# A transformer block's prelude on eight cores: other pieces and order of the first transfers, activation tables loaded early, other order of the first fills

## The chip, the cores and the metric

The kernel runs on the 8 cores of one Trainium2 chip, one program with different data on each. There is no traffic between cores. The metric is device time in microseconds (us) of the slowest core; lower is better.

## The reference

A block of attention and a mixture of experts over 2048 tokens of 128 values, with scales and shifts that come from a small vector `c`:

```python
mod = (silu(c) @ wmod).reshape(1, 6, 1, -1)
sa, ca, ga, sb, cb, gb = (mod[:, n] for n in range(6))
ga = (2 * (ga >= 0) - 1) * maximum(abs(ga), 0.25)      # gb alike
h = layernorm(x) * (1 + ca) + sa
x = x + ga * attention(h, W_qkv, W_out)                # 16 heads of 64, softmax over 2048 keys
h = layernorm(x) * (1 + cb) + sb
x = x + gb * experts(h, Wg, W1, W2, W3)                # 8 experts of 256 hidden units, top 2
```

All of it is float32.

## The kernel before, in words

Each core owns 256 query tokens and reads all 2048 tokens as keys; the host rolls x so that a core's own tokens come first. Projections are folded: for a pair of heads (a *group*, 8 in all) the key weights, scaled by the modulation, are multiplied with the query weights to `qk`, and queries `q` are `qk` times the own modulated tokens. Scores are then taken against the normalised, transposed tokens `zt` directly. Float32 products are made of three matmuls on parts (`_high`, `_low`) in the type fp32r.

The work is written out by hand for each engine, with semaphores between them. There is no scheduler: each engine runs its function from top to bottom, so an instruction that waits holds up all behind it on its engine.

**SyncE (SP)** issues all transfers, in the order of lines 376 to 395: `c`, the first third of `wmod`, quarter 0 of x, half of the key weights `wk`, quarters 1 and 2, half of the query weights `wq_t`, quarter 3, the rest of `wmod`, the other halves, `wv`, `wout`. x lies in HBM as [128, 16, 128]: a partition has 8 KB in a row, of which a quarter takes 2 KB.

**The prelude** (all before the first score matmul, L1281) goes on like this:

- ScalarE (ACT): silu of `c` (L505), `c_wide` (L508); with TensorE's product the modulation `mods` (L530, L531) and from it the matrix `cmat_k` (L534) and `cmat_v` (L536, L537).
- VectorE (DVE): for each quarter of x, four tiles each: statistics (L724), means (L731), and then one Newton step on the reciprocal root. Its pieces (`chunk_roots`, L740, L745, L747, L749) are mixed with the statistics of the next quarter. L740 stands behind the wait for the next quarter's landing. L745 waits for ScalarE's estimate `rstd` from a logarithm (L541) and an exponential (L543), `chunk_root`. Then follow the shift (L798) and the normalised tiles `z_own` and `z_aug` (L769), most `z_aug` tiles on GpSimd (L435).
- TensorE (PE): it fills banks of PSUM by name, in the order of the table `START_FILLS`, whose number is the bank: `mods`, `bk_first` (key weights of the first pair, L1066), `m_first` (its `qk`, L1072), `own` (own tokens transposed, L1099), `bk0` (three more key pairs), `q0` (first queries, L1078), `z0`, `m0`, `z1` (transposed tokens of two quarters, L1111), `mods2`, and between maxima `z2`, `z3`, `q1`; `m1` last. `fill` waits until the last user of the same bank is read.
- ScalarE copies the filled banks in the same order (L518, L523, L526, L557, L564), mixed with the four `chunk_root`s, and stages the tokens once more for GpSimd (L567), which makes `zt_low` (L441), the gates and `zv_low` (L457).
- TensorE takes upper bounds of the scores (L1147) and VectorE their maxima (L812): nine before the first scores, since queries carry the negative maximum (L827).

**Behind it** come 64 steps: three score matmuls for each piece (L1281 to L1283), exponential (L638) and rounding (L643) on ScalarE, the low part `p_low` (L356) on VectorE, in steps 1 to 5 on GpSimd, and the products with the values (L1313, L1314, L1323). Fills of later groups are put into the first 25 steps; step 1 needs `q2`, step 4 `bv0`, which reads `cmat_v`. The experts end the kernel.

The change touches the transfers, the prelude's part of ScalarE and TensorE, and the table. ScalarE's part of before reads:

```python
chunk_root(0)
act.wait_ge(zeroed, 1)
key_weights(slice(0, 1), filled_by("bk_first")[:, 0:P], act_took)
chunk_root(1)
query_key_weights(slice(0, 1), filled_by("m_first")[:, 0:2 * P], act_took)
```

Of the kernel before, what the change touches and what calls it, by code (L numbers as in the profile page):

```python
# [27 lines left out]
P = 128  # L28
# [51 lines left out]
START_FILLS = {"mods": 0, "bk_first": 4, "m_first": 5, "own": 2, "bk0": 1, "q0": 7, "z0": 0, "m0": 3, "z1": 1, "mods2": 6,  # L80
               "z2": 2, "z3": 3, "q1": 6, "m1": 7}
# [9 lines left out]
def build_program():  # L91
    nc = bass.Bass("TRN2", target_bir_lowering=False)

    def dram_in(name, shape):
        return nc.dram_tensor(name, shape, F32, kind="ExternalInput").ap()

    X = dram_in("x_dram", [P, KT, P])
# [12 lines left out]
    def sb(name, shape, dt=F32, where=ctx):  # L110
        return where.enter_context(nc.sbuf_tensor(name, shape, dt))
# [4 lines left out]
    with ctx:  # L116
# [31 lines left out]
        eps = sb("eps", [P, 1])  # L148
# [226 lines left out]
        def _(sp):  # L375
            sp.dma_start(silu_c[:, 0:1], C).then_inc(c_in, 16)
            sp.dma_start(wmod[:, 0:2 * P], WMOD[:, 0:2 * P]).then_inc(wmod_in[0], 16)
            half_heads, half_groups = HEADS * DH // 2, GROUPS // 2
            wk_half = [slice(half_heads * n, half_heads * (n + 1)) for n in range(2)]
            wq_half = [slice(half_groups * n, half_groups * (n + 1)) for n in range(2)]  # L380
            sp.dma_start(x[:, 0:4, :], X[:, 0:4, :]).then_inc(x_in[0], 16)
            sp.dma_start(wk[:, wk_half[0]], WK[:, wk_half[0]]).then_inc(wk_in[0], 16)
            for n in (1, 2):
                sp.dma_start(x[:, 4 * n:4 * n + 4, :], X[:, 4 * n:4 * n + 4, :]).then_inc(x_in[n], 16)
            sp.dma_start(wq_t[:, wq_half[0], :], WQ_T[:, wq_half[0], :]).then_inc(wq_in[0], 16)
            sp.dma_start(x[:, 12:16, :], X[:, 12:16, :]).then_inc(x_in[3], 16)
            sp.dma_start(wmod[:, 2 * P:6 * P], WMOD[:, 2 * P:6 * P]).then_inc(wmod_in[1], 16)
            sp.dma_start(wk[:, wk_half[1]], WK[:, wk_half[1]]).then_inc(wk_in[1], 16)
            sp.dma_start(wq_t[:, wq_half[1], :], WQ_T[:, wq_half[1], :]).then_inc(wq_in[1], 16)
# [112 lines left out]
        def _(act):  # L502

            act.wait_ge(c_in, 16)
            act.activation(silu_c[:, 1:2], silu_c[:, 0:1], ACT.Silu).then_inc(silu_c_ok, 1)  # L505
            act.wait_ge(silu_c_ok, 1)
            act.wait_ge(consts, 1)
            act.activation(c_wide[:, :], ones[:, :], ACT.Copy, scale=silu_c[:, 1:2]).then_inc(c_wide_ok, 1)  # L508

            def filled_by(name):  # L510
                act.wait_ge(filled, start_fills.index(name) + 1)
                return start_bank(name)
# [22 lines left out]
            act.wait_ge(act_took, 1)  # L535
            act.copy(cmat_v[:, 1:P], cmat_k[:, 1:P])  # L536
            act.copy(cmat_v[:, 0:1], mods[:, 0:1]).then_inc(cmat_ok, 1)  # L537
# [11 lines left out]

            act.wait_ge(consts, CONST_EPS)  # L550
            chunk_root(0)
            act.wait_ge(zeroed, 1)
            key_weights(slice(0, 1), filled_by("bk_first")[:, 0:P], act_took)
            chunk_root(1)
            query_key_weights(slice(0, 1), filled_by("m_first")[:, 0:2 * P], act_took)
# [13 lines left out]
            turned_tokens(0)  # L569
            query_key_weights(slice(1, 2), filled_by("m0")[:, 0:2 * P], act_took)  # L570
            turned_tokens(1)
# [13 lines left out]
            start_queries(1)  # L585
            act.copy(zv_high[:, :, :], z_aug[:, :, :]).then_inc(zv_high_ok, 1)
# [457 lines left out]
        def _(pe):  # L1044
# [56 lines left out]
            scaled_weights(fill("bk0"), range(1, 4), wk, cmat_k).then_inc(filled, 1)  # L1101

# [368 lines left out]
```

## Time and profile before

| | |
|---|---|
| median of 3 runs | 303.19 us (303.09 to 303.52) |
| profiled execution, span of its slowest core | 302.2 us |
| spans of the eight cores | 297.3 to 302.2 us |
| difference of the median to that span | 0.95 us |
| TensorE busy | 272.4 us, 90% |
| VectorE busy | 220.3 us, 73% |
| ScalarE busy | 177.6 us, 59% |
| GpSimd busy | 71.7 us, 24% |

The record has the profiled execution's span alone and no separate device time of it; a run's time includes what lies around the span. A span runs from a core's first to its last instruction. Times in views are microseconds from the core's first instruction; the idle time in square brackets is that of the engine just ahead of the instruction, with the work that ended it. A matmul in float32 shows as two records where the type is not fp32r, hence "x2" for one matmul. "L541" is a line of the kernel before.

### The profile page before, as it was taken

Reading aid. Unit: us, or ns where it says so; the run is one execution under the profiler, and the core shown is the slowest. Engines: PE = TensorE matmul, PEld = TensorE weight load, DVE = VectorE, ACT = ScalarE, POOL = GpSimd, SP = SyncE. Lnnn points to the kernel's source line nnn. Section 1 sums busy time; section 2 is a strip of 40 time slices with the busy share of each in tenths; the row PEclk is TensorE's granted clock in tenths of the full one; section 3 lists DMA queues with packets and bytes.
Section 4 is the critical chain, followed back from the end, with each engine's and each line's share of the span. In section 5 each row is a group of like instructions: output and inputs, shape, how many; then the busy total and the mean of one; then the engine's idle time right before and its main releaser. Section 6 shows DMA issues by size and latency. Waiting matters only on the chain.

```text
span 302.2 us, 5015 instructions; the slowest of 8 cores (297.3 to 302.2 us)
## 1 busy us (share of the span) xinstructions
PE 272.4 (90%) x1427; PEld 229.5 (76%) x1427; DVE 220.3 (73%) x384; ACT 177.6 (59%) x226; POOL 71.7 (24%) x64
## 2 busy tenths in 40 slices
PE   1397789999999999999999949599999999999986
PEld 1275579998878888888888738378888889997666
DVE  2588965576877778868888898978888654476871
ACT  3476626556665666667566524257567677764671
POOL 5159963570000000000001999600000000000210
PEclk9999979999999999999999988979999999999999
DMA  6940000000000000000075000000000000000000
GB/s 79 301 92 3 0 0 2 0 4 0 0 2 1 0 2 1 0 2 0 0 220 201 0 0 2 0 0 0 2 1 0 4 0 2 0 2 1 0 3 18
DMA packets 3586, 7.16 MB, mean 24 GB/s; under 512 B 588, under 2 KB 1896, under 8 KB 3176
## 3 DMA queue, kind: packets, MB, share of 16 engines
q1 hardware_dynamic: 3560, 6.84, 8.4%
q8 instruction: 13, 0.21, 0.3%
q14 instruction: 13, 0.11, 0.1%
HBM read 6.69 MB, written 0.13 MB: 23 GB/s over the span
## 4 chain that ended last, share of the span: by engine, by line
PE 76%; DVE 9%; issue 8%; ACT 3%; DMA 2%; DVEq 0%; SPq 0%; POOL 0%; ACTq 0%; POOLq 0%
PE psum L1147 10%; PE psum L1282 9%; PE psum L1283 9%; PE psum L1281 9%; PE psum L1323 9%; PE psum L1313 9%; PE psum L1314 9%; DVE p_low L356 3%; DMA x<-x_dram 2%; PE psum L1221 2%; DVE max_parts L812 2%; PE psum L1078 2%; PE psum L1209 1%; PE psum L1066 1%; PE psum L1072 1%
## 5 line engine op out<-in xcount | busy, mean ns | idle before, releaser
L812 DVE TENSOR_REDUCE max_parts<-psum 128x1 f32<-128x512 f32 x128 | 86.8, 689 | 37.0 <-PE psum L1147 34.2
L638 ACT ACTIVATE probs<-psum 128x1024 f32<-128x1024 f32 x63 | 64.7, 1027 | 78.2 <-PE psum L1283 63.7
L356 DVE TENSOR_TENSOR p_low<-probs,p_high 128x1024 fp32r<-128x1024 f32 x58 | 86.5, 1492 | 10.3 <-ACT p_high L643 9.5
L643 ACT CAST p_high<-probs 128x1024 fp32r<-128x1024 f32 x63 | 66.1, 1050 | 8.8
L1281 PE MATMUL psum<-q_high,zt_high 128*128 128x512 f32 (+1 forms) x160 | 60.2, 377 | 0.0
L1282 PE MATMUL psum<-q_low,zt_high 128*128 128x512 f32 (+1 forms) x160 | 56.3, 352 | 0.0
L1283 PE MATMUL psum<-q_high,zt_low 128*128 128x512 f32 (+1 forms) x160 | 56.2, 352 | 0.0
L1147 PE MATMUL psum<-zt_high,q_high 128*128 128x512 f32 x128 | 52.1, 411 | 3.8 <-DVE max_parts L812 3.5
L1313 PE MATMUL psum<-p_high,zv_high 128*128 128x512 f32 (+1 forms) x160 | 54.6, 353 | 0.0
L1314 PE MATMUL psum<-p_high,zv_low 128*128 128x512 f32 (+1 forms) x160 | 54.4, 352 | 0.0
L1323 PE MATMUL psum<-p_low,zv_high 128*128 128x512 f32 (+1 forms) x160 | 41.3, 356 | 3.5 <-DVE p_low L356 3.5
L1314 PEld LDWEIGHTS psum<-p_high,zv_low 128*128 128x128 f32 x160 | 31.1, 194 | 4.3
L1313 PEld LDWEIGHTS psum<-p_high,zv_high 128*128 128x128 f32 x160 | 31.1, 194 | 4.0
L1323 PEld LDWEIGHTS psum<-p_low,zv_high 128*128 128x128 f32 x160 | 27.3, 194 | 8.5 <-issue 4.2
L1283 PEld LDWEIGHTS psum<-q_high,zt_low 128*128 128x128 f32 x160 | 30.5, 191 | 4.1
L1282 PEld LDWEIGHTS psum<-q_low,zt_high 128*128 128x128 f32 x160 | 30.6, 191 | 3.8
L1281 PEld LDWEIGHTS psum<-q_high,zt_high 128*128 128x128 f32 x160 | 30.7, 192 | 3.6
L1147 PEld LDWEIGHTS psum<-zt_high,q_high 128*128 128x128 f32 x128 | 24.6, 193 | 10.8 <-issue 6.8
L478 POOL TENSOR_TENSOR w<-w,gate_rows 128x2048 f32<-128x2048 f32 x1 | 5.4, 5354 | 98.8 <-DMA w<-w_dram 98.8
L498 POOL TENSOR_SCALAR up<-up,comb 128x256 f32<-128x256 f32 x6 | 2.8, 481 | 93.4 <-DVE comb L959 93.4
L356 POOL TENSOR_TENSOR p_low<-probs,p_high 128x1024 fp32r<-128x1024 f32 x5 | 12.9, 2573 | 11.5 <-ACT p_high L643 11.5
L850 DVE SCALAR_TENSOR_TENSOR y<-psum,rden,y 128x128 f32<-128x128 f32 x28 | 8.5, 346 | 2.8 <-DVE rden L841 2.8
(148 smaller groups left out, 289.0 us busy)
## 6 DMA issues: line engine op xcount, KB each, us to landing
w<-w_dram SPq DMA_DIRECT2D x3, 1024.0 KB, 11.6
x<-x_dram SPq DMA_DIRECT2D x4, 256.0 KB, 7.5
wk<-wk_dram SPq DMA_DIRECT2D x2, 256.0 KB, 7.9
wq_t<-wq_t_dram SPq DMA_DIRECT2D x2, 256.0 KB, 8.3
wv<-wv_dram SPq DMA_DIRECT2D x1, 512.0 KB, 9.8
wout_pairs<-wout_dram SPq DMA_DIRECT2D x2, 256.0 KB, 9.1
wmod<-wmod_dram SPq DMA_DIRECT2D x1, 256.0 KB, 7.5
wmod<-wmod_dram SPq DMA_DIRECT2D x1, 128.0 KB, 3.0
```

The source lines that it names most:

```text
L356: engine.tensor_tensor(p_low[:, s % SLOTS, :], probs[:, s % 2, :], p_high[:, s % SLOTS, :].bitcast(F32), ALU.subtract).then_inc(low_ok[by], 1)
L638: act.activation(probs[:, s % 2, :], psum[:, SCORE + 2 * (s % 2):SCORE + 2 * (s % 2) + 2, :] .rearrange("p a n -> p (a n)"), ACT.Exp, scal ...
L643: act.copy(p_high[:, s % SLOTS, :], probs[:, s % 2, :]).then_inc(high_ok, 1)
L812: dve.tensor_reduce(max_parts[:, g % 2, n:n + 1], aux_bank(work), AX_X, ALU.max).then_inc(aux_taken, 1)
L850: ins = dve.scalar_tensor_tensor(out=y[:, t, :], in0=blocks[:, t, 0:P], scalar=rden[:, 2 * n + t:2 * n + t + 1], in1=y[:, t, :], op0=ALU.m ...
L1147: pe.matmul(aux_bank(work), q_high[:, col:col + P], zt_high[:, BANK * c:BANK * (c + 1)], start=True, stop=True).then_inc(aux_filled, 1)
L1281: pe.matmul(bank, zt_high[:, keys], step_queries(q_high, s), start=True, stop=False)
L1282: pe.matmul(bank, zt_high[:, keys], step_queries(q_low, s), start=False, stop=False)
L1283: ins = pe.matmul(bank, zt_low[:, keys], step_queries(q_high, s), start=False, stop=True)
L1313: pe.matmul(sums(s), zv_high[:, tile, :], high, start=(first_of_sums(s) and i == 0), stop=False)
L1314: pe.matmul(sums(s), zv_low[:, tile, :], high, start=False, stop=False)
L1323: ins = pe.matmul(sums(s), zv_high[:, tile, :], low, start=False, stop=(last_of_sums(s) and i == len(parts(s)) - 1))
```

## The change

It does this:

- x lies in HBM as [4, 128, 4, 128], so that each quarter is a contiguous 256 KB; each partition's piece is 2 KB as before.
- The first transfer of key weights is 128 columns (64 KB in place of 256), the first of query weights one group (64 KB in place of 256). The order becomes x0, keys, x1, queries, x2, x3, rest of the keys (448 KB), rest of the queries (448 KB), rest of `wmod`, `wv`.
- ScalarE runs two dummy functions on one column of `ones`: a `Silu` before it waits for `c`, and a `Ln` behind `c_wide`. Each brings its table's load ahead.
- ScalarE copies `bk_first` ahead of the first `chunk_root`, `m_first` ahead of the second, and three more key pairs behind the last one and no longer between the third and the fourth. `z1` goes ahead of `m0`. The two copies to `cmat_v` go behind the second queries.
- TensorE fills `q0` ahead of `bk0`, and `z1` ahead of `m0`; `bk0` waits for the second part of the key weights, `m0` for that of the query weights. `z1` uses bank 3, `m0` and `z3` bank 1.

```diff
-START_FILLS = {"mods": 0, "bk_first": 4, "m_first": 5, "own": 2, "bk0": 1, "q0": 7, "z0": 0, "m0": 3, "z1": 1, "mods2": 6,
-               "z2": 2, "z3": 3, "q1": 6, "m1": 7}
+START_FILLS = {"mods": 0, "bk_first": 4, "m_first": 5, "own": 2, "q0": 7, "bk0": 1, "z0": 0, "z1": 3, "m0": 1, "mods2": 6,
+               "z2": 2, "z3": 1, "q1": 6, "m1": 7}
...
-            sp.dma_start(x[:, 0:4, :], X[:, 0:4, :]).then_inc(x_in[0], 16)
-            sp.dma_start(wk[:, wk_half[0]], WK[:, wk_half[0]]).then_inc(wk_in[0], 16)
-            for n in (1, 2):
-                sp.dma_start(x[:, 4 * n:4 * n + 4, :], X[:, 4 * n:4 * n + 4, :]).then_inc(x_in[n], 16)
-            sp.dma_start(wq_t[:, wq_half[0], :], WQ_T[:, wq_half[0], :]).then_inc(wq_in[0], 16)
-            sp.dma_start(x[:, 12:16, :], X[:, 12:16, :]).then_inc(x_in[3], 16)
+            wk_part = [slice(0, P), slice(P, HEADS * DH)]
+            wq_part = [slice(0, 1), slice(1, GROUPS)]
+            sp.dma_start(x[:, 0:4, :], X[0]).then_inc(x_in[0], 16)
+            sp.dma_start(wk[:, wk_part[0]], WK[:, wk_part[0]]).then_inc(wk_in[0], 16)
+            sp.dma_start(x[:, 4:8, :], X[1]).then_inc(x_in[1], 16)
+            sp.dma_start(wq_t[:, wq_part[0], :], WQ_T[:, wq_part[0], :]).then_inc(wq_in[0], 16)
+            for n in (2, 3):
+                sp.dma_start(x[:, 4 * n:4 * n + 4, :], X[n]).then_inc(x_in[n], 16)
+            sp.dma_start(wk[:, wk_part[1]], WK[:, wk_part[1]]).then_inc(wk_in[1], 16)
+            sp.dma_start(wq_t[:, wq_part[1], :], WQ_T[:, wq_part[1], :]).then_inc(wq_in[1], 16)
             sp.dma_start(wmod[:, 2 * P:6 * P], WMOD[:, 2 * P:6 * P]).then_inc(wmod_in[1], 16)
-            sp.dma_start(wk[:, wk_half[1]], WK[:, wk_half[1]]).then_inc(wk_in[1], 16)
-            sp.dma_start(wq_t[:, wq_half[1], :], WQ_T[:, wq_half[1], :]).then_inc(wq_in[1], 16)
...
+            act.wait_ge(consts, 1)
+            act.activation(warm[:, 0:1], ones[:, 0:1], ACT.Silu)
             act.wait_ge(c_in, 16)
             act.activation(silu_c[:, 1:2], silu_c[:, 0:1], ACT.Silu).then_inc(silu_c_ok, 1)
             act.wait_ge(silu_c_ok, 1)
-            act.wait_ge(consts, 1)
             act.activation(c_wide[:, :], ones[:, :], ACT.Copy, scale=silu_c[:, 1:2]).then_inc(c_wide_ok, 1)
+            act.activation(warm[:, 1:2], ones[:, 0:1], ACT.Ln)
...
+            act.wait_ge(zeroed, 1)
+            key_weights(slice(0, 1), filled_by("bk_first")[:, 0:P], act_took)
             act.wait_ge(consts, CONST_EPS)
             chunk_root(0)
-            act.wait_ge(zeroed, 1)
-            key_weights(slice(0, 1), filled_by("bk_first")[:, 0:P], act_took)
+            query_key_weights(slice(0, 1), filled_by("m_first")[:, 0:2 * P], act_took)
             chunk_root(1)
-            query_key_weights(slice(0, 1), filled_by("m_first")[:, 0:2 * P], act_took)
...
             chunk_root(2)
-            key_weights(slice(1, 4), filled_by("bk0")[:, 0:3 * P], act_took)
             start_queries(0)
             chunk_root(3)
+            key_weights(slice(1, 4), filled_by("bk0")[:, 0:3 * P], act_took)
...
+            bank = fill("bk0")
+            pe.wait_ge(wk_in[1], 16)
+            scaled_weights(bank, range(1, 4), wk, cmat_k).then_inc(filled, 1)
             pe.wait_ge(consts, 6)
             turn_tokens(0)
+            turn_tokens(1)
             bank = fill("m0")
             pe.wait_ge(act_took, act_takes.index("bk0") + 1)
+            pe.wait_ge(wq_in[1], 16)
             query_key_weights(bank, range(1, 2)).then_inc(filled, 1)
-            turn_tokens(1)
```

How the rows stand on ScalarE from the modulation to the second root, first before (L518 is the copy of key pairs, L541 and L543 logarithm and exponential, L523 the copy of `qk`):

```order
L534 ACTIVATE cmat_k<-spread,mods 128x128
L536 COPY cmat_v<-cmat_k 128x127
L537 COPY cmat_v<-mods 128x1
L541 ACTIVATE log_var<-mv,eps 128x4
L543 ACTIVATE rstd<-log_var 128x4
L518 COPY bk_pairs<-psum 64x128 x2
```

and in the changed kernel, where the same functions are L519, L539, L541 and L524:

```order
L535 ACTIVATE cmat_k<-spread,mods 128x128
L519 COPY bk_pairs<-psum 64x128 x2
L539 ACTIVATE log_var<-mv,eps 128x4
L541 ACTIVATE rstd<-log_var 128x4
L524 COPY qk<-psum 128x256
```

The key copy, and with it TensorE's matmul and the landing of the first key weights, now stands ahead of the first root; the `cmat_v` copies have left.

On ScalarE from the third root to the first staging, before:

```order
L543 ACTIVATE rstd<-log_var 128x4
L518 COPY bk_pairs<-psum 64x3x128 x2
L526 CAST q_high<-psum 128x512
L541 ACTIVATE log_var<-mv,eps 128x4
L543 ACTIVATE rstd<-log_var 128x4
L564 CAST zt_high<-psum 128x512
L523 COPY qk<-psum 128x256
L564 CAST zt_high<-psum 128x512
L567 COPY probs<-psum 128x512
```

and in the changed kernel:

```order
L541 ACTIVATE rstd<-log_var 128x4
L527 CAST q_high<-psum 128x512
L539 ACTIVATE log_var<-mv,eps 128x4
L541 ACTIVATE rstd<-log_var 128x4
L519 COPY bk_pairs<-psum 64x3x128 x2
L562 CAST zt_high<-psum 128x512 x2
L524 COPY qk<-psum 128x256
L565 COPY probs<-psum 128x512
```

The copy of three key pairs moved from ahead of the last root to between it and the first copy of turned tokens.

## Rows read from the trace of the kernel before

**Rows 1.** All cores: us from the first to the last instruction, mean granted TensorE clock
```profile
core 0: 302.2 us, clock 0.983
...
core 6: 301.5 us, clock 0.977
```

**Rows 2.** Chain that ended last, core 0: start us, us, what
```profile
1.96 7.03 DMA x<-x_dram
...
10.53 1.28 ACT L541
11.82 0.31 ACT log_var L541
...
12.52 0.16 DVE newton L745
...
27.21 0.70 DVE max_parts L812
```

**Rows 3.** Timeline of ScalarE (ACT), core 0: start us, us, instruction, idle before
```profile
3.57 1.28 ACT L505 ACT_TABLE_LOAD   x1 [3.57 <-DMA silu_c<-c_dram]
...
12.35 0.53 ACT L518 COPY bk_pairs<-psum 64x128 f32<-64x128 f32 x2
...
17.67 0.94 ACT L518 COPY bk_pairs<-psum 64x384 f32<-64x384 f32 x2
...
19.97 0.57 ACT L564 CAST zt_high<-psum 128x512 fp32r<-128x512 f32 x1
```

**Rows 4.** Timeline of VectorE (DVE), core 0, same columns
```profile
10.86 0.17 DVE L740 TENSOR_SCALAR half_var<-mv 128x4 f32<-128x4 f32 x1 [0.41 <-DMA x<-x_dram]
...
21.91 5.09 DVE L812 TENSOR_REDUCE max_parts<-psum 128x1 f32<-128x512 f32 x8
...
34.11 3.95 DVE L356 TENSOR_TENSOR p_low<-probs,p_high 128x1024 fp32r<-128x1024 f32 x1
```

**Rows 5.** Timeline of TensorE (PE), core 0
```profile
10.17 0.76 PE L1066 MATMUL psum<-cmat_k,wk 128*128 128x128 f32 x2 [3.97 <-DMA wk<-wk_dram]
...
28.80 0.47 PE L1281 MATMUL psum<-q_high,zt_high 128*128 128x256 f32 x1
...
38.91 0.47 PE L1147 MATMUL psum<-zt_high,q_high 128*128 128x512 f32 x1 [2.43 <-DVE max_parts L812]
```

**Rows 6.** Timeline of VectorE and TensorE, core 6
```profile
5.82 0.87 DVE L724 BATCH_NORM_STATS2 stats<-x 128x6 f32<-128x128 f32 x4 [2.49 <-DMA x<-x_dram]
...
11.60 0.17 DVE L740 TENSOR_SCALAR half_var<-mv 128x4 f32<-128x4 f32 x1 [4.42 <-DMA x<-x_dram]
...
11.94 0.16 DVE L745 TENSOR_TENSOR newton<-rstd 128x4 f32<-128x4 f32 x1
...
28.08 0.47 PE L1281 MATMUL psum<-q_high,zt_high 128*128 128x256 f32 x1
```

**Rows 7.** Windows, core 0: last three columns granted clock, DMA share, GB/s
```profile
4.00:7.00 3.00, 0.98 (x4) 0.93 (x4) 0.00 (x0) 2.02 (x6) 1.41 (x1) 1.00 0.91 103
7.00:9.00 2.00, 0.00 (x0) 0.00 (x0) 0.00 (x0) 0.46 (x3) 0.00 (x0) 1.00 0.94 261
9.00:12.00 3.00, 0.76 (x2) 0.50 (x2) 1.62 (x10) 1.46 (x2) 0.00 (x0) 1.00 0.96 285
12.00:15.00 3.00, 1.57 (x4) 0.91 (x5) 2.38 (x16) 1.65 (x7) 0.86 (x2) 1.00 0.99 332
```

**Rows 8.** Timeline of GpSimd (POOL), core 0
```profile
22.57 4.99 POOL L441 TENSOR_TENSOR zt_low<-probs,zt_high 128x512 fp32r<-128x512 f32 x4
...
32.40 4.58 POOL L457 TENSOR_TENSOR zv_low<-z_aug,zv_high 128x2048 fp32r<-128x2048 f32 x1
```

**Rows 9.** Windows, core 0, same columns as rows 7
```profile
39.00:40.00 1.00, 1.00 (x7) 1.00 (x8) 0.90 (x3) 0.00 (x0) 1.00 (x1) 0.88 0.00 0
40.00:43.00 3.00, 3.00 (x14) 2.81 (x13) 1.52 (x4) 2.07 (x2) 0.57 (x2) 0.50 0.00 0
43.00:44.00 1.00, 0.83 (x6) 0.53 (x5) 0.78 (x2) 0.00 (x0) 1.00 (x1) 0.92 0.00 0
```

More of the change, by code:

```diff
@@ L95, in dram_in @@
         return nc.dram_tensor(name, shape, F32, kind="ExternalInput").ap()
-    X = dram_in("x_dram", [P, KT, P])
+    X = dram_in("x_dram", [KEY_CHUNKS, P, KT // KEY_CHUNKS, P])
     C = dram_in("c_dram", [P, 1])
@@ L147, in build_program @@
         out_t = sb("out_t", [P, OWN])
-        eps = sb("eps", [P, 1])
+        eps, warm = sb("eps", [P, 1]), sb("warm", [P, 2])
         rank = sb("rank", [P, QT, E])
@@ L377, in _ @@
             sp.dma_start(wmod[:, 0:2 * P], WMOD[:, 0:2 * P]).then_inc(wmod_in[0], 16)
-            half_heads, half_groups = HEADS * DH // 2, GROUPS // 2
-            wk_half = [slice(half_heads * n, half_heads * (n + 1)) for n in range(2)]
-            wq_half = [slice(half_groups * n, half_groups * (n + 1)) for n in range(2)]
-            sp.dma_start(x[:, 0:4, :], X[:, 0:4, :]).then_inc(x_in[0], 16)
-            sp.dma_start(wk[:, wk_half[0]], WK[:, wk_half[0]]).then_inc(wk_in[0], 16)
-            for n in (1, 2):
-                sp.dma_start(x[:, 4 * n:4 * n + 4, :], X[:, 4 * n:4 * n + 4, :]).then_inc(x_in[n], 16)
-            sp.dma_start(wq_t[:, wq_half[0], :], WQ_T[:, wq_half[0], :]).then_inc(wq_in[0], 16)
-            sp.dma_start(x[:, 12:16, :], X[:, 12:16, :]).then_inc(x_in[3], 16)
+            wk_part = [slice(0, P), slice(P, HEADS * DH)]
[8 more added lines that the diff above has]
+            sp.dma_start(wq_t[:, wq_part[1], :], WQ_T[:, wq_part[1], :]).then_inc(wq_in[1], 16)
             sp.dma_start(wmod[:, 2 * P:6 * P], WMOD[:, 2 * P:6 * P]).then_inc(wmod_in[1], 16)
-            sp.dma_start(wk[:, wk_half[1]], WK[:, wk_half[1]]).then_inc(wk_in[1], 16)
-            sp.dma_start(wq_t[:, wq_half[1], :], WQ_T[:, wq_half[1], :]).then_inc(wq_in[1], 16)
             sp.dma_start(wv[:, :], WV).then_inc(wv_in, 16)
@@ L534, in _ @@
             act.activation(cmat_k[:, :], spread[:, :], ACT.Copy, scale=mods[:, 1:2]).then_inc(act_took, 1)
-            act.wait_ge(act_took, 1)
-            act.copy(cmat_v[:, 1:P], cmat_k[:, 1:P])
-            act.copy(cmat_v[:, 0:1], mods[:, 0:1]).then_inc(cmat_ok, 1)
             def inverse_root(n, tiles):
@@ L569, in _ @@
             turned_tokens(0)
+            turned_tokens(1)
             query_key_weights(slice(1, 2), filled_by("m0")[:, 0:2 * P], act_took)
-            turned_tokens(1)
             stage(0)
@@ L585, in _ @@
             start_queries(1)
+            act.wait_ge(act_took, act_takes.index("mods") + 1)
+            act.copy(cmat_v[:, 1:P], cmat_k[:, 1:P])
+            act.copy(cmat_v[:, 0:1], mods[:, 0:1]).then_inc(cmat_ok, 1)
             act.copy(zv_high[:, :, :], z_aug[:, :, :]).then_inc(zv_high_ok, 1)
@@ L1100, in _ @@
             ins.then_inc(filled, 1)
-            scaled_weights(fill("bk0"), range(1, 4), wk, cmat_k).then_inc(filled, 1)
             def turn_tokens(n):
@@ L1465 @@
         rolled = np.concatenate([X[OWN * c:], X[:OWN * c]], axis=0)
-        in_maps.append({"x_dram": np.ascontiguousarray(rolled.reshape(KT, P, P).transpose(1, 0, 2)), **shared})
+        chunks = rolled.reshape(KEY_CHUNKS, KT // KEY_CHUNKS, P, P).transpose(0, 2, 1, 3)
+        in_maps.append({"x_dram": np.ascontiguousarray(chunks), **shared})
     r = run_bass_kernel_spmd(build_program(), in_maps, core_ids=list(range(CORES)))
```

## The prediction

> **What bounds the kernel now.** I read the cores first [rows 1]. All eight run the same program, and the time is that of the slowest: core 0 here at 302.2 us, core 6 next at 301.5. Both show a TensorE clock a little under full. The profile page says that TensorE is busy for 90% of the span, and the part behind the prelude is a fixed sequence of matmuls that the change doesn't touch. So its worth is decided before the first score matmul (L1281), and I followed the chain of waits up to there.
>
> In core 0 the chain [rows 2] begins with the first quarter of x: its transfer is issued at 1.96 and landed at 8.99. Statistics and means follow, then at 10.53 a load of an activation table for 1.28 us, the logarithm at 11.82 and the first Newton step at 12.52. From there the reader is to see that nothing is waited for but VectorE itself: one chunk after another, then nine maxima, of which eight start at 21.91 and take 5.09 us together [rows 4]. The first score matmul starts at 28.80 [rows 5], 16.28 us behind the first Newton step.
>
> Core 6 [rows 6] got its first quarter 3.2 us sooner (statistics at 5.82 in place of 9.09 in core 0's record, which is 8.99 of rows 2 and a tenth of a microsecond). It then stood still for 4.42 us until the second quarter, since the instruction at L740 waits for that one. Its Newton step starts at 11.94, 0.34 us behind that wait's end, and its first score at 28.08, 16.14 behind the Newton step. **The first Newton step is the clock of the prelude**: the rest follows 16.1 to 16.3 us later whatever the transfers did. There are two ways to it: x's first quarter, then logarithm and exponential (core 0), or x's second quarter (core 6).
>
> Behind the first scores comes one more chain. GpSimd is busy without a break from 22.57 to 36.98 [rows 8], the last 4.58 us of it with `zv_low`. VectorE's first `p_low` takes 3.95 us and ends at 38.06 [rows 4], and TensorE stands still for 2.43 us until 38.91 [rows 5]. That chain starts from the last `z_aug` tile, so from the same clock. It moves with the rest and gives nothing of its own.
>
> **The change part by part, core 0.**
>
> Own time: 302.2 us of span. The runs' median is 303.19, so 0.95 us lie around the span, and I add them at the end.
>
> *Both tables early.* The table load of 1.28 us at 10.53 is on the chain. It goes to a dummy `Ln` behind `c_wide`. There it runs beside TensorE's modulation matmuls and, after those, in a stretch in which ScalarE waits anyhow until 10.53; what covers it is the wait for x. The first load, 1.28 us at 3.57 [rows 3], starts when `ones` is there and no longer behind `c`. It was never on the chain of the roots. Together: -1.28 us. If x came so early that the cover is gone, x's second quarter would hold the Newton step, so nothing is lost. The Trainium skill (ScalarE: Activation LUTs, What ACT_TABLE_LOAD costs) gives a switch of tables 1283 ns and a drain of 1380 ns more; by that page the term would be -2.66 and the time 1.4 us lower. The trace has its logarithm at 11.82, right at the load's end [rows 2], so a drain is not seen there, and I keep 1.28.
>
> *First key copy ahead of the first root.* ScalarE now copies `bk_first` before the first logarithm. The matmul started at 10.17, just behind the landing of the key weights, and took 0.76 [rows 5]; the copy takes 0.53 [rows 3]; with 0.1 between them twice, the copy ends 1.5 us behind the landing. From x's landing to the logarithm's place it was 8.99 to 10.53, 1.54 us. So it costs as much as the key weights land behind x. Before, 256 KB of them came 1.1 us later (10.1 against 8.99). Now it is 64 KB: 0.2 us at 285 to 332 GB/s [rows 7], and I take 0.25. Bounds: 0 if they land together, 1.05 if the small transfer is as late as the large one was.
>
> *Second quarter.* The 192 KB taken from in front of x's second quarter are worth 0.7 us at 285 GB/s; 0.6 at 332; 1.9 at the 103 GB/s of the early stretch [rows 7]. In core 0 the wait at L740 ended at 10.86 [rows 4], which would allow a Newton step at 11.2; with 0.7 less, 10.5. The other way gives 12.52 - 1.28 + 0.25 = 11.49, which is later, so this term adds nothing in core 0. In core 6 it is all there is: 11.94 - 0.7 = 11.24.
>
> *x by contiguous quarters.* Each partition's piece stays 2 KB. Only the step between pieces in HBM goes, from 8 KB to 2 KB. The trace of before has no such transfer. From above: no change, 8.99. From below: the first quarter as early as core 6 had it with the old layout, 5.7, so 3.2 us off. I take 0: the slow stretch is one of time and not of layout. From 4 to 7 us core 0 moved 103 GB/s, with key weights in it as well, and from 9 to 12, when quarters two and three of the same 8 KB step were under way, 285 [rows 7].
>
> *Order of the later fills.* The copy of three key pairs (0.94 us [rows 3]) now stands between the last root and the first token copy (19.97 [rows 3], ends 20.54). So that copy ends 0.94 later against the roots. VectorE began its maxima at 21.91, 1.37 us behind it; 0.43 is left for a matmul that takes 0.47 [rows 5]. Later copies are pushed by the same 0.94 and the fifth maximum is nearly at its limit too. I take 0.15. Bounds: 0 (the query copy ahead of it, now earlier, leaves room) and 0.94 (no cover at all).
>
> *What moves at no cost.* The wait of `bk0` for the second part of the key weights has z0 and z1 queued behind it. That part ends 1.8 MB into the queue; 103, 261, 285 GB/s over their windows [rows 7] bring 1.8 MB by about 12 to 13 us, and `bk0` is wanted at 19 or so. The later half of the modulation weights moves back two places in SP's queue, to some 16 us, and is needed behind z1. The two `cmat_v` copies go from idle time at 7 us to in front of `zv_high`, 0.5 us on an engine four microseconds ahead of its reader GpSimd. With `z3` and z1 in other banks no wait is added that ends last.
>
> **Sum:** 302.2 - 1.28 + 0.25 + 0.15 = 301.3 of span in core 0. Core 6: 301.5 - 0.7 + 0.15 = 300.95, below it. With 0.95 around the span: **302.3 us**.
>
> **The rivals.**
>
> *The layout pays.* The Trainium skill (DMA: Bandwidth & Descriptors, Latency and other measured facts) has row pitches at large powers of two slow, and contiguous tiles as a cure; its pitches are 512 KiB and more, far above ours. In this kernel it would be this: the first quarter lands near 5.8, the key weights behind it, the logarithm's way gives 5.8 + 1.8 + 0.7 = 8.3, and the second quarter decides somewhere between that and 10.9 (core 6's 11.60 less 0.7). The gain is then 1.6 to 4.2 us in core 0, the time 299.1 to 301.7. For it: the first quarter took 7 us to land. Against it: rows 7, and core 6 had it early in the old layout. Chance 0.25.
>
> *The gain is swallowed by ScalarE's order.* All of the 0.94 us lands on the maxima. Then -1.28 + 0.25 + 0.94 = -0.1: 303.1 us. For it: the cover of 0.43 us against a matmul of 0.47. Against it: the second maximum onwards, whose matmuls run ahead of VectorE. Chance 0.12.
>
> *TensorE's clock takes it back, and more.* After the standstill that ends at 38.91, core 0 shows a granted clock of 0.50 from 40 to 43, and 0.88 and 0.92 in the microseconds beside it [rows 9]: some 3.4 us at the lower level of 1.2 GHz, in which at most 1.7 us of matmul work is lost. The prelude's new start and order shift where such a stretch falls. If the core that ends last gets one more of them, it loses 1.7 against the 0.9 of the sum: 303.19 - 0.88 + 1.7 = 304.0. It decides from the first additional stretch on the last core. For it: core 0 and core 6 differ from the rest mostly in this. Against it: the standstills keep their length. Chance 0.08.
>
> **How the numbers follow.** My forecast has 0.55: with its bounds 301.9 to 302.8. About 0.2% (0.6 us) is what a measurement of this kernel can tell from no change, so faster means under 302.6. A fifth of the forecast's chance lies above that. Faster: 0.45 + 0.25 = 0.70, and 0.02 from the edge of the second rival: 0.72. Same: 0.10 + 0.10 = 0.20. Slower: 0.08. The range reaches down over most of the layout case and up over the swallowed one: 300.2 to 303.2.
>
> **What would show it.** In the profile after: no table load between x's landing and the first logarithm; the key copy's end and the means' end close together in front of it; the first Newton step near 11.5 in late cores and 11.2 in early ones; the first score 16.3 to 16.5 behind it. I am wrong if x's quarters land at other times than before (the layout case, Newton step well under 11), if the score comes more than 16.8 behind the Newton step (swallowed), or if the prelude is earlier and the end is not (clock).

## The result and the profile after

| | before | changed |
|---|---|---|
| median, same chip | 303.36 us (303.09 to 304.28, 4 runs) | 300.26 us (298.54 to 300.52, 4 runs) |
| profiled execution, span of the slowest core | 302.2 us | 297.0 us (its time 298.54) |

The ratio is 0.988, with a 95% interval of 0.985 to 0.991 (the two medians alone would give 0.990): faster by 3.1 us in the medians. Forecast were 302.3 us, 0.9 less than before. The direction and the range held (300.2 to 303.2, at their low end), the likeliest case did not; what came has the time of the first rival, the layout that pays. Executions in which one half of the cores shows a lower clock are left out of the ratios below, which leaves three of ten for `e1_old_layout`.

The cores of the changed kernel, to be read beside [rows 1]:

```profile
core 0: 295.6 us, clock 0.983
...
core 7: 297.0 us, clock 0.989
```

**The transfers.** The windows of core 0, columns as in [rows 7]:

```profile
4.00:7.00 3.00, 1.61 (x6) 1.37 (x6) 0.99 (x6) 1.94 (x5) 1.40 (x1) 1.00 0.94 295
7.00:9.00 2.00, 1.23 (x3) 0.50 (x2) 1.18 (x10) 1.02 (x4) 0.00 (x0) 1.00 1.03 220
9.00:12.00 3.00, 0.73 (x3) 0.29 (x2) 2.90 (x19) 1.44 (x4) 1.47 (x3) 1.00 0.89 284
```

The first stretch moved 295 GB/s in place of 103, the second 220 in place of 261, and from 9 us on it is the same 284 as before. In the kernel before each core has one of the two early windows at 88 to 113 GB/s; in the changed one no core has either under 207. In the eight cores x's first quarter now lands at 5.2 to 6.7 us (before at 5.7 to 9.0) and the second at 6.6 to 8.1 (before at 10.1 to 11.4).

**ScalarE, core 7** (the last), columns as in [rows 3]:

```profile
4.17 1.28 ACT L509 ACT_TABLE_LOAD   x1
5.47 0.20 ACT L509 ACTIVATE warm<-ones 128x1 f32<-128x1 f32 x1
...
6.84 0.40 ACT L535 ACTIVATE cmat_k<-spread,mods 128x128 f32<-128x128 f32 x1
8.35 0.53 ACT L519 COPY bk_pairs<-psum 64x128 f32<-64x128 f32 x2 [1.11 <-PE psum L1067]
8.91 0.30 ACT L539 ACTIVATE log_var<-mv,eps 128x4 f32<-128x4 f32 x1
...
37.70 1.03 ACT L639 ACTIVATE probs<-psum 128x1024 f32<-128x1024 f32 x1 [2.96 <-PE psum L1286]
```

The last row is the third exponential. The table load is out of the way at 5.45. What holds the first logarithm is the key copy ahead of it, that waits for TensorE's product, that for `cmat_k`, that for the modulation weights. TensorE's rows of core 7 show the two ends of it, and below them the wait ahead of the second step's bounds, 1.60 us where [rows 5] have 2.43:

```profile
5.38 0.99 PE L1061 MATMUL psum<-silu_c,wmod 128*128 128x1 f32 x4 [5.38 <-DMA wmod<-wmod_dram]
7.49 0.77 PE L1067 MATMUL psum<-cmat_k,wk 128*128 128x128 f32 x2 [1.12 <-ACT cmat_k L535]
...
27.06 0.47 PE L1284 MATMUL psum<-q_high,zt_high 128*128 128x256 f32 x1
...
36.36 0.47 PE L1150 MATMUL psum<-zt_high,q_high 128*128 128x512 f32 x1 [1.60 <-DVE max_parts L813]
```

**VectorE, core 7**, beside [rows 4]:

```profile
7.87 0.17 DVE L741 TENSOR_SCALAR half_var<-mv 128x4 f32<-128x4 f32 x1
...
9.60 0.16 DVE L746 TENSOR_TENSOR newton<-rstd 128x4 f32<-128x4 f32 x1 [1.37 <-ACT rstd L541]
...
20.16 5.11 DVE L813 TENSOR_REDUCE max_parts<-psum 128x1 f32<-128x512 f32 x8 [1.18 <-PE psum L1150]
...
32.39 3.12 DVE L356 TENSOR_TENSOR p_low<-probs,p_high 128x1024 fp32r<-128x1024 f32 x1
```

The Newton step waits 1.37 us for ScalarE. The maxima now wait 1.18 us for TensorE, where in [rows 4] no such wait stands. From Newton step to first score it is 27.06 - 9.60 = 17.46 us, 1.2 more than before.

**GpSimd, core 7**, beside [rows 8]; the gates are the five operations between `zt_low` and `zv_low`:

```profile
20.02 4.99 POOL L440 TENSOR_TENSOR zt_low<-probs,zt_high 128x512 fp32r<-128x512 f32 x4 [0.43 <-ACT probs L565]
24.96 1.11 POOL L445 TENSOR_SCALAR gate_sign<-gate_rows 128x256 f32<-128x256 f32 x1
...
29.84 4.59 POOL L456 TENSOR_TENSOR zv_low<-z_aug,zv_high 128x2048 fp32r<-128x2048 f32 x1
34.38 3.37 POOL L356 TENSOR_TENSOR p_low<-probs,p_high 128x1024 fp32r<-128x1024 f32 x1
```

**TensorE's clock**, core 7, to be read beside [rows 9]: the stretch at the lower level is gone.

```profile
38.00:44.00 6.00, 5.65 (x44) 5.00 (x43) 3.79 (x7) 3.62 (x5) 2.37 (x1) 1.00 0.00 0
```

In the profile before, 6 of 8 cores have such a stretch near 40 us (cores 3 and 7 have none); in this one no core. Between the third and the fifth exponential of ScalarE lie 10.3 us in all cores after and in cores 3 and 7 before, 11.1 to 11.4 in the six others: a stretch costs about 1 us, not the 1.7 that the third rival allowed.

### The profile page after: what moved, and what is told of

It is laid out like the page before. It is cut to its first block, busy times and chain, and to the rows that moved or that the text cites. A ratio compares the mean times of both kernels' runs of the same rounds, so it can differ in the third digit from the quotient of the medians.

```text
span 297.0 us, 5019 instructions; the slowest of 8 cores (293.1 to 297.0 us)
## 1 busy us (share of the span) xinstructions
PE 271.0 (91%) x1427; PEld 227.8 (77%) x1427; DVE 220.0 (74%) x384; ACT 178.4 (60%) x228; POOL 71.7 (24%) x64
## 4 chain that ended last, share of the span: by engine, by line
PE 81%; DVE 8%; issue 6%; ACT 3%; DMA 1%; DVEq 0%; SPq 0%; ACTq 0%
PE psum L1150 10%; PE psum L1284 10%; PE psum L1285 10%; PE psum L1286 9%; PE psum L1326 9%; PE psum L1317 9%; PE psum L1316 9%; DVE p_low L356 4%; PE psum L1079 2%; PE psum L1224 2%; DVE max_parts L813 2%; PE psum L1067 2%; DMA wmod<-wmod_dram 1%; PE psum L1073 1%; PE psum L1212 1%
## 5 line engine op out<-in xcount | busy, mean ns | idle before, releaser
L1316 PE MATMUL psum<-p_high,zv_high 128*128 128x512 f32 (+1 forms) x160 | 53.4, 347 | 0.0
L1317 PE MATMUL psum<-p_high,zv_low 128*128 128x512 f32 (+1 forms) x160 | 53.4, 347 | 0.0
L1317 PEld LDWEIGHTS psum<-p_high,zv_low 128*128 128x128 f32 x160 | 30.2, 189 | 4.1
L1316 PEld LDWEIGHTS psum<-p_high,zv_high 128*128 128x128 f32 x160 | 30.2, 189 | 3.9
L1150 PEld LDWEIGHTS psum<-zt_high,q_high 128*128 128x128 f32 x128 | 24.3, 190 | 10.1 <-issue 6.4
L477 POOL TENSOR_TENSOR w<-w,gate_rows 128x2048 f32<-128x2048 f32 x1 | 4.6, 4603 | 97.7 <-DMA w<-w_dram 97.7
L1224 PEld LDWEIGHTS psum<-w_vo,u_sb 128*128 128x128 f32 x64 | 9.8, 199 | 1.3 <-issue 0.2
## 6 DMA issues: line engine op xcount, KB each, us to landing
w<-w_dram SPq DMA_DIRECT2D x3, 1024.0 KB, 10.5
wv<-wv_dram SPq DMA_DIRECT2D x1, 512.0 KB, 10.1
```

The costliest lines, as they stand in the source:

```text
L1150: pe.matmul(aux_bank(work), q_high[:, col:col + P], zt_high[:, BANK * c:BANK * (c + 1)], start=True, stop=True).then_inc(aux_filled, 1)
L1224: ins = pe.matmul(bank[:, OWN * i:OWN * i + P + 1], u_sb[:, g % 2, P * b:P * (b + 1)], w_vo[:, 2 * g + head, 0:P + 1], start=True, stop=True)
L1316: pe.matmul(sums(s), zv_high[:, tile, :], high, start=(first_of_sums(s) and i == 0), stop=False)
L1317: pe.matmul(sums(s), zv_low[:, tile, :], high, start=False, stop=False)
```

## The experiments

Ratios are to the kernel before on the same chip, with 95% intervals (its median was 305.2 us for e1 to e4, 303.1 for a0 and e5 to e7, 302.8 for e8 to e11, 303.4 for e12 and e13). The other columns are medians over the eight cores of each profile, in us: landing of x's first quarter, first Newton step, first score matmul, TensorE's wait ahead of the second step's bounds (*stand*), the number of cores with a stretch at granted clock 0.5 near 40 us, and the start of the third exponential, the first one behind that wait. The two profiles of the changed kernel (changed, a0_after) differ by 0.5 us in most of these columns, so a difference of that size between two rows is not shown by the rows alone.

| | x0 | Newton | score | stand | cores | third exp | ratio |
|---|---|---|---|---|---|---|---|
| before | 7.7 | 12.0 | 28.1 | 2.41 | 6 | 39.6 | |
| changed | 5.8 | 8.9 | 26.5 | 1.60 | 0 | 37.1 | 0.988 (0.985 to 0.991) |
| e1_old_layout | 6.9 | 10.8 | 28.4 | 1.61 | 0 | 39.1 | 0.994 (0.989 to 0.999) |
| e2_only_layout | 6.2 | 10.3 | 26.5 | 2.40 | 4 | 37.9 | 0.992 (0.989 to 0.995) |
| e3_only_tables | 7.4 | 11.1 | 27.3 | 2.40 | 4 | 38.9 | 0.997 (0.994 to 1.000) |
| e4_only_pieces | 7.1 | 11.5 | 27.8 | 2.40 | 4 | 39.0 | 0.999 (0.996 to 1.001) |
| a0_after | 6.3 | 9.4 | 27.0 | 1.60 | 0 | 37.6 | 0.991 (0.988 to 0.995) |
| e5_pairs_early | 6.1 | 9.2 | 26.5 | 2.23 | 5 | 37.8 | 0.994 (0.992 to 0.997) |
| e6_root_first | 6.5 | 9.1 | 26.6 | 1.62 | 0 | 37.3 | 0.986 (0.983 to 0.989) |
| e7_both | 6.0 | 9.1 | 26.3 | 2.24 | 5 | 37.6 | 0.990 (0.985 to 0.995) |
| e8_padded | 6.0 | 9.2 | 27.0 | 1.62 | 0 | 37.6 | 0.991 (0.988 to 0.994) |
| e9_layout_pieces | 6.1 | 9.6 | 25.8 | 2.40 | 4 | 37.3 | 0.992 (0.990 to 0.995) |
| e10_gates_later | 6.1 | 9.2 | 26.7 | 0.35 | 0 | 35.5 | 0.981 (0.978 to 0.985) |
| e11_root_gates | 6.0 | 8.3 | 25.9 | 0.33 | 0 | 34.7 | 0.980 (0.977 to 0.982) |
| e12_all3 | 6.1 | 8.5 | 26.1 | 0.33 | 0 | 34.9 | 0.978 (0.976 to 0.980) |
| e13_before_gates | 7.5 | 12.1 | 28.3 | 0.47 | 0 | 37.1 | 0.989 (0.987 to 0.992) |

### The parts of the change, one at a time

**The changed kernel with x's old layout.**

```diff
-    X = dram_in("x_dram", [KEY_CHUNKS, P, KT // KEY_CHUNKS, P])
+    X = dram_in("x_dram", [P, KT, P])
...
```

> The changed kernel with x in HBM as before ([128, 16, 128]), all else kept. Theory L (the contiguous quarters brought x early): the first quarter lands at 5.7 to 9.0 us again depending on the core, the first Newton step in late cores near 11, 11.5 at most, and the time is near 302, 1.5 to 2.5 us above the changed kernel's 300.26. Rival P (the small key and query transfers brought it): the first quarter lands before 6.7 in all cores as in the changed kernel, and the time stays at 300.3.

**The kernel before with the new layout alone**, the same edit the other way.

> The kernel before with contiguous quarters of x and nothing else. Theory L: the first quarter lands at 5.2 to 6.7 us, the table load then runs from about 7.5 to 8.8, the Newton step starts at 9.5 or when the second quarter is there (about 8 to 9); first score 16.2 behind it, 25.7, and the time is 3 us below before, 300.3. Rival P: landing and time as before, 303.3.

**The kernel before with the two dummy functions alone.**

```diff
+            act.wait_ge(consts, 1)
+            act.activation(warm[:, 0:1], ones[:, 0:1], ACT.Silu)
...
+            act.activation(warm[:, 1:2], ones[:, 0:1], ACT.Ln)
```

> The kernel before with the two dummy functions and nothing else. My step of the prediction: the table load leaves the chain in cores whose first quarter is late; Newton step 12.5 becomes 11.2 there, and nothing changes in cores held by the second quarter (11.1 to 11.9). The last core then gains 0.6 to 1.3 us: 302.1 to 302.8. Rival: the load's time comes back elsewhere, 303.3.

**The kernel before with the small first transfers and their order alone**, x in the old layout.

```diff
+            wk_part = [slice(0, P), slice(P, HEADS * DH)]
+            wq_part = [slice(0, 1), slice(1, GROUPS)]
...
```

> The kernel before with the small first key and query transfers, their order, and TensorE's waits for the later parts; old layout, old order of fills and roots. Theory L: x's first quarter as late as before (up to 9.0), the second 0.6 us sooner; since late cores are held by the first quarter and the table load, the time is 303.0 to 303.4, unless bk0, now ahead in TensorE's order, waits for the large key transfer (landing 13 to 14 us), which is early enough. Rival P: the first quarter lands before 6.7 and the time falls to about 300.5.

Measured: with the old layout the changed kernel keeps about half of its gain, and the layout alone brings 0.8%. The layout alone did not bring x early everywhere: in e2 the first quarter landed at 7.6 and 8.2 us in two cores and at 5.6 to 6.5 in the six others, and the second at 8.9 to 9.9. In e1 the windows of core 0 read

```profile
4.00:7.00 3.00, 0.97 (x4) 0.88 (x4) 1.25 (x8) 1.88 (x5) 1.39 (x1) 1.00 0.82 95
7.00:9.00 2.00, 0.76 (x2) 0.50 (x2) 0.00 (x0) 0.43 (x2) 0.00 (x0) 1.00 0.88 87
9.00:12.00 3.00, 1.04 (x2) 0.50 (x2) 1.31 (x9) 0.59 (x3) 0.00 (x0) 1.00 0.86 318
```

so 95 and 87 GB/s up to 9 us, and 318 from there, with quarters three and four in the same old layout. Core 0 is the clearest of the eight: from 4 to 9 us it moved 91 GB/s, the others 104 to 233. The slowness was seen only where both were there, the early microseconds and the step of 8 KB. The first quarter alone gives an uneven picture: in e1 it landed at 5.2 to 6.0 us in four cores and at 7.9 to 8.4 in the four others, and in the first four the second quarter was late instead (10.1 to 10.4 against 9.2 to 9.7). That is why core 6 of the kernel before could look as if the layout were harmless. Its own windows have the slow stretch too, only later (162 and 89 GB/s, where core 0 [rows 7] had 103 and 261):

```profile
4.00:7.00 3.00, 0.98 (x4) 0.93 (x4) 1.08 (x7) 1.91 (x6) 1.41 (x1) 1.00 1.04 162
7.00:9.00 2.00, 0.68 (x2) 0.50 (x2) 0.17 (x3) 1.88 (x5) 0.00 (x0) 1.00 0.86 89
```

Tables alone took 0.8 us off the Newton step's median and 0.3% off the time; the interval touches no change. Small pieces alone gave 0.5 us at the Newton step, no more than two profiles of one kernel can differ, and nothing that can be told in the time: the bytes in front of x's second quarter are fewer, but x's own are slow.

**Layout and pieces without tables and order.** (The two edits above together.)

> The kernel before with the contiguous quarters and the small first transfers of key and query weights, without the early tables and without ScalarE's and TensorE's new order. If layout and small pieces gain together what neither does alone: first quarter at 5.9 or so, second at 7.2 to 7.7, Newton step at 9.2 to 9.9 (the table load of 1.28 us is on the way to it again), first score 16.1 to 16.3 behind it. Theory that GpSimd's chain and the standstill behind it set the end: the standstill stays 2.2 to 2.5 us and most cores keep a stretch of granted clock 0.5 near 40 us, ratio 0.990 to 0.993. Rival, that the first score is the clock: the score at 25.5 to 26.1 is earlier than in the changed kernel, so the ratio is 0.987 or lower.

Measured: the second quarter at 7.2 as in the changed kernel, where either edit alone had left it at 9.6 to 9.9. The first score is the earliest of all kernels with the gates in place (25.8), yet the third exponential is no earlier than after the change and the ratio is 0.992. The first score isn't the clock.

### What about the layout is slow

**The changed kernel with a row of 8.5 KB per partition:** one row again, but 512 unused bytes behind each.

```diff
-    X = dram_in("x_dram", [KEY_CHUNKS, P, KT // KEY_CHUNKS, P])
+    X = dram_in("x_dram", [P, KT * P + P])
...
```

> The changed kernel, but x in HBM with one row per partition again, now 8.5 KB from row to row (8 KB and 512 unused bytes), so a quarter is 128 pieces of 2 KB spread over 1 MB and no power of two apart. If the 8 KB step itself is what was slow, x's first quarter lands under 6.7 us on all cores, the first Newton step is at 8.9 to 9.4 and the time is that of the changed kernel (ratio 0.987 to 0.991). If it is that a quarter's pieces do not stand in one contiguous block, it is as with the old layout in the changed kernel: first quarter near 6.9 as the median and 8 to 9 on some cores, Newton step near 10.8, ratio 0.994.

Measured, core 0's windows of this kernel:

```profile
4.00:7.00 3.00, 1.18 (x5) 1.15 (x6) 1.25 (x8) 2.08 (x5) 1.39 (x1) 1.00 0.80 219
7.00:9.00 2.00, 1.23 (x4) 0.78 (x4) 0.45 (x4) 1.02 (x4) 0.00 (x0) 1.00 1.08 231
```

219 and 231 GB/s in place of 95 and 87, first quarter at 6.0 as the median, one core at 7.4, ratio 0.991. The pieces are as small and spread over slightly more memory than in the old layout. So it is the step of 8 KB that is slow, and for the first two quarters contiguity isn't needed. The later ones are not quite as early as contiguous: the third lands at 10.7 and the fourth at 11.4 us, against 9.0 and 10.5 in a0_after; the time doesn't show it. The Trainium skill (DMA: Bandwidth & Descriptors, Latency and other measured facts) has row pitches at large powers of two slow and a padded pitch, or contiguous tiles, as cures. These runs agree in kind for the first 9 us, at a pitch of 8 KB and with a pad of 512 bytes. From 9 to 12 us the kernel before moved 226 to 406 GB/s in its eight cores with the same pitch, so there they don't. Why it is only slow early was not tried.

### ScalarE's order

**The changed kernel again**, on the chip of the next three.

> The changed kernel itself, on the same chip as the next ones, as their measure. Ratio to before 0.985 to 0.991 as on record; first Newton step 8.4 to 9.6, first score 17.2 to 18.0 behind it, third exponential 17.7 us behind the start of GpSimd's zt_low.

**The copy of three key pairs back ahead of the last root.**

```diff
+            key_weights(slice(1, 4), filled_by("bk0")[:, 0:3 * P], act_took)
             chunk_root(3)
-            key_weights(slice(1, 4), filled_by("bk0")[:, 0:3 * P], act_took)
```

> The changed kernel with the copy of three key pairs ahead of the last root again, as before. Theory G (behind the prelude GpSimd's chain from zt_low on is the clock): the first score comes 16.2 us behind the Newton step again and no longer 17.4, but zt_low starts only 0.3 sooner, VectorE's p_low and TensorE stand still longer by the difference, and the third exponential and the time gain 0.3 us at most (or lose 1 where a stretch of lower clock follows the longer standstill). Theory F (the first score is the clock, as the prediction had it): all of the 1.2 us is gained, time 0.4% below the changed kernel.

**The first root back ahead of the first key copy.**

```diff
+            act.wait_ge(consts, CONST_EPS)
+            chunk_root(0)
             act.wait_ge(zeroed, 1)
             key_weights(slice(0, 1), filled_by("bk_first")[:, 0:P], act_took)
-            act.wait_ge(consts, CONST_EPS)
-            chunk_root(0)
```

> The changed kernel with the first root ahead of the first key copy, as before. If the key copy holds the root (means ready at x's landing plus 1.45, logarithm now 0.3 to 1.2 later than that), the Newton step starts 0.6 to 0.9 us sooner, at 8.0 to 8.3, bounded by the second quarter plus 0.4, and all behind it too: time 0.6 to 0.9 us (0.2 to 0.3%) below the changed kernel. Rival: the modulation's way (its landing, cmat_k, key matmul) holds the queries, so that the time stays.

**Both.**

> Both edits of e5_pairs_early and e6_root_first. Theory G: Newton step 0.6 to 0.9 sooner, zt_low 0.9 to 1.2 sooner, time 0.9 to 1.2 us below the changed kernel. Theory F: 1.8 to 2.1 us below.

Measured: the root first gains 0.35 us at the Newton step as the difference of medians, but x's first quarter landed 0.26 us later in e6 than in a0. Counted from that landing in each core, the Newton step comes 3.14 us behind it in a0 and 2.25 in e6 (3.11 and 2.27 in e10 and e11): the key copy costs 0.8 to 0.9 us there. The time is 0.5% lower than a0_after's, with intervals that overlap by a hair; that is 1.6 us, of which the third exponential shows 0.3, so most of it is not explained. The pairs early bring the first score 0.5 us forward, yet the ratio is 0.3% higher, with overlapping intervals again: the gain that theory F wanted is not there. What the rows show is that the wait of TensorE grows back from 1.60 to 2.23 us and that five cores have the stretch at the lower clock again. Both together (e7) had a third exponential no earlier than a0_after's and the ratio 0.990 against 0.991: neither theory's time came, the 0.9 to 1.2 us of G as little as the 1.8 to 2.1 of F. In that profile the second quarter landed at up to 9.8 us and held the Newton step in some cores.

The pairs early also give back only a part of what the order costs. From Newton step to first score it is 16.2 us before and 17.4 to 17.6 with the change; in e5 it is still 17.2. TensorE's rows of the changed kernel, core 7, have what stands ahead of the maxima:

```profile
13.27 2.05 PE L1079 MATMUL psum<-a_own,qk 128*128 128x256 f32 x4 [0.91 <-ACT a_own L555]
15.11 1.35 PE L1067 MATMUL psum<-cmat_k,wk 128*128 128x128 f32 x6
...
18.25 0.67 PE L1073 MATMUL psum<-bk_pairs,wq_t 128*128 128x256 f32 x2 [0.92 <-ACT bk_pairs L519]
...
19.57 0.71 PE L1150 MATMUL psum<-zt_high,q_high 128*128 128x512 f32 x2
```

`bk0` is made behind `q0`, copied, and only then come `m0` (18.25), the second modulation and the first bound (19.57). Behind the Newton step, as medians, the copy of the key pairs starts at 5.15 us before, 7.3 with the change and still 7.1 in e5; the first bound's matmul at 8.2, 9.9 and 9.7. So the pairs ahead of the last root can't win much while TensorE makes `q0` ahead of `bk0`. No run put that order back: that it has the rest of the 1.2 us is read from these rows and not shown by an experiment.

### GpSimd's chain

From the start of `zt_low` to the third exponential it is 40.42 - 22.57 = 17.85 us in core 0 before, and 37.70 - 20.02 = 17.68 in core 7 after, whatever the score did. The row of before is

```profile
40.42 1.02 ACT L638 ACTIVATE probs<-psum 128x1024 f32<-128x1024 f32 x1 [3.96 <-PE psum L1283]
```

In all twelve profiles in which the gates stand ahead of `zv_low` the median of this distance over the cores is 17.66 to 17.71 us, while the one from first score to third exponential goes from 10.63 to 11.49. The way in core 0 before: `zv_low` ends at 36.98, VectorE's `p_low` at 38.06, the maxima behind it free a bank for TensorE's bound at 38.91, and the exponential follows its score matmuls. To test it, the gates' five operations were taken out of that chain. They went behind GpSimd's `p_low` of the second and the third step, where it is idle.

```diff
-            pool.wait_ge(act_took, act_takes.index("mods2") + 1)
-            pool.tensor_scalar(sign, gate, 0.0, 2.0, ALU.is_ge, ALU.mult).then_inc(gate_steps, 1)
...
+            after_low = {2: (0, 1, 2), 3: (3, 4)}
...
+                for n in after_low.get(s, ()):
+                    gate_step(n)
```

**The changed kernel with that edit.**

> The changed kernel, with GpSimd's five gate operations taken from ahead of zv_low to behind its p_low of the second and the third step. Theory that GpSimd's chain is the clock behind the first scores: zv_low starts 2.5 to 3.4 us sooner, VectorE's first p_low (3.5 to 4 us beside it) falls to under 2.5, TensorE's standstill before the second step's bounds goes from 1.6 to under 0.6 us, the third exponential starts 1 to 3 us sooner, and the time is 0.3 to 0.8% below the changed kernel's: ratio 0.981 to 0.988. Rival, that the end is set by the first score and the matmuls behind it: ratio stays 0.989 to 0.992.

**That, and the first root first.**

> As the run before, with the first root ahead of the first key copy on ScalarE as well. If the two are independent, the Newton step is at 9.0 to 9.1 and the time another 0.2 to 0.5% lower: ratio 0.977 to 0.985. If the prelude's earlier part is swallowed once GpSimd's part is shorter, it is the same as the run before within 0.2%.

**That, and the pairs early.**

> The run with the first root first and the gates later, and with the copy of three key pairs back ahead of the last root as well. The first score comes 16.1 to 17.2 us behind the Newton step in place of 17.6. If GpSimd's chain is now so short that the first score is the clock, the third exponential comes 0.5 to 1.3 us sooner than in the run with root and gates, and the ratio is 0.975 to 0.979. If GpSimd is still the clock, or the standstill and a stretch of lower clock come back, the third exponential stays within 0.3 us of it and the ratio is 0.979 to 0.984.

**The kernel before with the gates later and nothing else.**

> The kernel before with the gates later and nothing else. Theory that GpSimd's chain, not the first score, sets the end: Newton step and first score stay (12.0 and 28.1 as medians), the standstill of 2.4 us before the second step's bounds goes to under 0.6, the stretches of granted clock 0.5 at 40 us go, the third exponential starts 2 to 3 us sooner, and the ratio is 0.985 to 0.992 although the prelude is as late as before. Rival, the first score as clock: ratio 0.998 to 1.002.

Measured in the last one, core 0, GpSimd's timeline behind `zt_low`:

```profile
28.07 4.60 POOL L445 TENSOR_TENSOR zv_low<-z_aug,zv_high 128x2048 fp32r<-128x2048 f32 x1 [0.43 <-ACT zv_high L595]
35.70 2.40 POOL L356 TENSOR_TENSOR p_low<-probs,p_high 128x1024 fp32r<-128x1024 f32 x1 [3.04 <-ACT p_high L652]
```

VectorE's first `p_low` of the same core:

```profile
34.19 1.21 DVE L356 TENSOR_TENSOR p_low<-probs,p_high 128x1024 fp32r<-128x1024 f32 x1
```

and ScalarE's third exponential:

```profile
37.67 1.02 ACT L647 ACTIVATE probs<-psum 128x1024 f32<-128x1024 f32 x1 [1.13 <-PE psum L1292]
```

Newton step and first score are where they were, within 0.3 us. `zv_low` starts at 28.07 and not at 32.40 [rows 8], VectorE's `p_low` no longer meets it and takes 1.21 us where it took 3.95 [rows 4], the wait and the lower clock are gone, and the third exponential is 2.5 us earlier. The ratio is 0.989 (0.987 to 0.992). Moving five small operations (4.9 us on GpSimd) is worth as much as the whole change studied here. The rival expectation, no change, is out.

On top of the change the same edit brings 0.981, at the lower end of what was expected, and VectorE's `p_low` takes 1.2 us there too. The third exponential starts 8.8 us behind the first score in every core of all four kernels with the gates later, and 15.0 to 15.8 behind `zt_low`: now the score is the clock. So the root first and the pairs early should count; with the first one the Newton step comes 1.0 us sooner than in e10 (at 8.3 us, where 9.0 to 9.1 were expected), the third exponential 0.8 sooner, and the time is 0.2% lower within overlapping intervals. Root, pairs and gates together have the lowest ratio, 0.978 (0.976 to 0.980), at 296.5 us. That is 3.8 us below the changed kernel's 300.26; the kernel before was alike on the two chips (303.38 and 303.36). Against e11 it is a tie: the third exponential was within 0.3 us as the second expectation of that run had it, but not for its reason, since no wait came back. Its pairs give only 0.35 us between Newton step and score (17.24 us against 17.59), just outside the 16.1 to 17.2 that were expected.

## Why the prediction was wrong

- **"x by contiguous quarters ... I take 0: the slow stretch is one of time and not of layout."** This is the term that failed: it was put at nothing in the sum. The layout alone is worth 1.7 us at the Newton step and 0.8% (2.4 us), and with the small pieces beside it the second quarter comes 3.4 us sooner. The argument took 285 GB/s from 9 to 12 us as proof that the step of 8 KB does no harm; it does, up to 9 us. Core 6's early first quarter was the second half of the argument, and its late second quarter, 4.42 us of idle time [rows 6], was the same slowness in another place. The rival that had the mechanism right was there, with 299.1 to 301.7 and a chance of 0.25. That the time fell into its range is in part luck: it knew nothing of the clock stretches that went (about 1 us), nor of the order's cost.
- **Tables, -1.28.** The mechanism held: no load stands between x and the logarithm, and in e3 the Newton step moves by 0.8 as a median, by less in cores that the second quarter holds. The drain with which the Trainium skill (ScalarE: Activation LUTs, What ACT_TABLE_LOAD costs) would make it -2.66 isn't seen in the changed kernel either: the load of 4.17 ends at 5.45 and the next function starts at 5.47.
- **Key copy ahead of the root, +0.25.** The term was sized by the key weights' landing behind x. They land 0.2 to 0.4 behind it, as said. But with x early the modulation weights, landed at 5.1 in core 7, and the chain through `cmat_k` and TensorE hold the copy instead. VectorE is done with the means at 7.87 and the logarithm starts at 8.91: 1.0 us in that core, and 0.8 to 0.9 as medians counted from x's landing (e6 against a0, e11 against e10). So this term was too small by 0.6 us, though within its bound of 1.05.
- **Second quarter, -0.7 in core 6 and 0 in core 0.** Small pieces alone moved the second quarter from 10.6 to 9.9, just 0.7. Together with the layout it was 3.4.
- **Order of the later fills, +0.15.** From Newton step to score it cost 1.2 us (17.4 against 16.2), above the upper bound of 0.94. The wait of 1.18 us ahead of the maxima has all of it. The second rival had the size, 0.94, but its mechanism, the copy of three key pairs behind the last root, is only 0.35 of it by e5 and e12; the prediction left out that `bk0` itself comes later when TensorE makes `q0` ahead of it, and with it `m0` and the first bound; the rows above read so, and no run takes it apart. Only about 0.4 us of the cost reached what follows, for the next reason.
- **"The first Newton step is the clock of the prelude"** and GpSimd's chain **"moves with the rest and gives nothing of its own".** True up to the first score, false behind it. What followed was set by GpSimd: Newton step to `zt_low` is 10.05 us in core 0 before and 10.42 in core 7 after, so of the order's 1.2 us that chain felt 0.4, and the later score only shortened TensorE's wait, 2.41 to 1.60. With it the lower clock left, about 1 us in six cores.
- **The clock rival (304.0)** had its direction wrong: near 40 us stretches went, none came. Its "against", that the standstills keep their length, was wrong as well: 2.4 became 1.6.

Adding up, by medians over the cores: Newton step 3.05 us earlier, `zt_low` 2.45, third exponential 2.5, and 1 us more in the cores whose stretch at the lower clock went. The median time fell by 3.1 us. What sets the cores apart behind that point, later stretches of clock among it, was not taken apart.

## What to carry to other kernels

Judge a transfer's rate by where it stands in time and in memory at once: a fast stretch later on clears neither. Follow the chain past the first milestone: here the first score looked like the clock, while a small job on GpSimd (five operations, 4.9 us) decided the start of everything behind it, and a constant distance between two events over several kernels showed which one it was. Before moving copies on the engine ahead of the milestone, move what isn't needed yet out of the slow engine's chain.

## What the runs showed of the hardware

- From 4 to 9 us the eight cores each moved 123 to 183 GB/s with x's 2 KB pieces 8 KB apart (kernel before), 210 to 236 with the pieces 8.5 KB apart, 210 to 274 contiguous (changed kernel). From 9 to 12 us the 8 KB step moved 226 to 406. Key and query weights are in these windows too.
- VectorE's `p_low` took 3.95 us where it began 2.87 us before `zv_low`'s end, 3.12 where 2.04 before it, and 1.21 without it: each time it ended 1.1 us behind GpSimd's instruction, as if its own work began only then. GpSimd's `p_low` took 3.37 us beside VectorE's and 2.40 alone. The Trainium skill (SBUF — State Buffer, section "SBUF: two separate sides") has VectorE and GpSimd share one pair of ports under an exclusive lock, held for a whole instruction; both pairs of numbers agree.
- With a wait of 2.2 to 2.4 us of TensorE, 4 to 6 of eight cores showed 3.4 us at granted clock 0.5, from 0.4 us before to 1.5 us behind the wait's end; with 1.6 us or less no core did, nor did the five cores that waited 1.8 to 1.95. Why the others with the long wait show none is open.
